# A graph layer and a mixture of experts on one core: single-block teams at the start, a written-out tail, and dense products moved into the first sweep

**Trace summary.** One profiled execution on the slowest core, in us unless ns is written; L12 is line 12 of the kernel. 1 busy time (PEld: TensorE's weight loads), 2 busy tenths in 40 slices (PEclk: granted clock), 3 DMA queues, 4 the chain that ended last, 5 costly groups with the idle time before them and its releaser, 6 DMA issues.

```text
span 428.7 us, 6817 instructions
## 1 busy us (share of the span) xinstructions
PE 368.3 (86%) x2350; PEld 233.7 (55%) x2350; DVE 308.5 (72%) x768; ACT 253.8 (59%) x564; POOL 269.0 (63%) x311
## 2 busy tenths in 40 slices
PE   5879988999999999986754936999999999898764
PEld 4545544555565666644322614767675757564541
DVE  5787837857686997937648774989897888864621
ACT  5868644331115757894957467877868686662210
POOL 5843557777777887777778877787777777200000
PEclk9999989899999999999695996999999999998986
DMA  7801138777777656698665567777677777300100
GB/s 237 297 2 50 69 110 249 223 239 246 230 233 238 185 162 196 198 276 314 193 185 162 165 180 199 220 214 208 215 210 213 214 214 223 110 24 26 50 26 24
DMA packets 32450, 75.37 MB, mean 176 GB/s; under 512 B 10888, under 2 KB 10888, under 8 KB 32416
## 3 DMA queue, kind: packets, MB, share of 16 engines
q0 software_dynamic: 17920, 58.73, 47.0%
q1 hardware_dynamic: 14496, 16.20, 10.9%
HBM read 66.53 MB, written 8.39 MB: 175 GB/s over the span
## 4 chain that ended last, share of the span: by engine, by line
POOL 36%; PE 35%; issue 12%; DVE 6%; ACT 6%; DMA 3%; SPq 1%; POOLq 0%; ACTq 0%; DVEq 0%
POOL rows L480 36%; PE bank L1074 18%; PE bank L1188 8%; PE bank L1145 5%; DMA acc<-in_x_dram 2%; PE bank L1108 1%; DMA rows<-h_dram,at_i 1%; ACT wg_in L680 1%; ACT xn L525 1%; ACT junk L515 1%; DVE sharedT L1006 1%; ACT junk L517 1%; PE bank L1276 1%; ACT ratio_rows L570 1%; DVE wgT L767 1%
## 5 line engine op out<-in xcount | busy, mean ns | idle before, releaser
L480 POOL DMA_INDIRECT rows<-h_dram,at_i x224 | 241.1, 1076 | 74.8 <-issue 67.4
L1188 PE MATMUL bank<-rows,wsel 128*128 128x512 f16 x448 | 122.7, 393 | 11.1 <-DVE rows L875 7.1
L570 ACT ACTIVATE ratio_rows<-rows,ratio 128x512 f16<-128x512 f16 x128 | 81.5, 711 | 28.5 <-DMA rows<-h_dram,at_i 28.4
L1188 PEld LDWEIGHTS bank<-rows,wsel 128*128 128x128 f16 x448 | 60.6, 138 | 51.4 <-issue 14.2
L1074 PE MATMUL bank<-w2s,sharedT 128*128 128x512 f16 x192 | 47.4, 400 | 5.4 <-DVE sharedT L1006 5.4
L1074 PE MATMUL bank<-wgT,xnT 128*128 128x512 f16 x192 | 47.0, 397 | 2.2 <-DVE xnT L780 2.1
L875 DVE TENSOR_TENSOR rows<-rows,ratio_rows 128x2048 f16<-128x2048 f16 x32 | 39.0, 1219 | 10.2 <-ACT ratio_rows L570 10.1
L1145 PE MATMUL bank<-sort_tiles 128*128 128x192 f16 (+1 forms) x256 | 45.1, 341 | 1.1 <-DVE sort_tiles L811 1.1
L1074 PE MATMUL bank<-xnT,w1s 128*128 128x256 f16 (+1 forms) x432 | 45.1, 268 | 0.0
L1074 PEld LDWEIGHTS bank<-xnT,w1s 128*128 128x128 f16 x432 | 40.0, 102 | 5.3
L1145 PEld LDWEIGHTS bank<-sort_tiles 128*128 128x128 f16 x256 | 29.1, 116 | 13.7 <-DVE sort_tiles L811 1.9
(11 more groups left out here) (167 smaller groups left out, 535.6 us busy)
## 6 DMA issues: line engine op xcount, KB each, us to landing
out_dram<-result SPq DMA_DIRECT2D x16, 256.0 KB, 3.6
rows<-h_dram,at_i POOLq DMA_INDIRECT x224, 3.9
acc<-in_x_dram SPq DMA_DIRECT2D x3, 1024.0 KB, 9.2
h_dram<-result SPq DMA_DIRECT2D x8, 256.0 KB, 3.9
h_dram<-sharedT SPq DMA_DIRECT2D x7, 256.0 KB, 3.8
acc<-in_x_dram SPq DMA_DIRECT2D x2, 512.0 KB, 4.1
wg_in<-in_L_gnn_weight_dram SPq DMA_DIRECT2D x1, 1024.0 KB, 7.2
sort_tiles<-in_L_ffn_W_dram SPq DMA_DIRECT2D x4, 256.0 KB, 6.6
```

The costliest lines, as they stand in the source:

```text
L480: g.indirect_dma_start(row_tile(n, t), None, h_dram[0:EARLY * P if c == ONE else N, :], bass.IndirectOffsetOnAxis(ap=at_i[c][:, b, t:t + 1 ...
L570: last = nc.scalar.activation(ratio_rows[:, k % 2, t, :], row_tile(n, sub * TI + t)[:, 0:D], ACT.Copy, scale=ratio[c][:, b, sub * TI + t:s ...
L1188: last = nc.tensor.matmul(out_ap, left, right, start=(first and t == 0 and i == 0), stop=(t == m - 1 and i == len(terms) - 1))
```

**Starting point.**

| what | value |
|---|---|
| time, median of 3 | 434.56 us |
| the profiled execution | 430.45 us, span 428.7 us |
| TensorE matmul busy | 368.3 us (86%) |
| VectorE busy | 308.5 us (72%) |
| GpSimd busy | 269.0 us (63%) |
| ScalarE busy | 253.8 us (59%) |
| GpSimd's indirect DMA issues | 224, 241.1 us |
| chain that ended last | POOL 36%, PE 35%, issue 12%, DVE 6%, ACT 6% |

**Task.**

```python
def _L0_gnn_ref(x, weight, row, col, vals):        # row = src, col = dst
    h = jnp.einsum('nf,ef->ne', x, weight)
    msgs = vals[:, None] * h[col]
    return jax.ops.segment_sum(msgs, row, num_segments=N_NODES)

def _L0_ffn_ref(x, Wg, bg, W1, b1, W2, b2):
    gate_scores = jax.nn.softmax(xt @ Wg + bg, axis=-1)
    topk_scores, topk_idx = jax.lax.top_k(gate_scores, TOP_K)
    topk_scores = topk_scores / jnp.sum(topk_scores, axis=-1, keepdims=True)
    combine = jnp.sum(jax.nn.one_hot(topk_idx, N_EXPERTS) * topk_scores[..., None], axis=1)
    h = jax.nn.gelu(jnp.einsum('td,edf->etf', xt, W1) + b1[:, None, :], approximate=False)
    expert_out = jnp.einsum('etf,efd->etd', h, W2) + b2[:, None, :]
    return jnp.einsum('te,etd->td', combine, expert_out)

x = x + _L0_gnn_ref(_layernorm(x), L0_gnn_weight, src, dst, edge_weight)
x = x + _L0_ffn_ref(_layernorm(x)[None], Wg, bg, W1, b1, W2, b2)[0]
```

**Change tried.** Blocks 0 and 1 become teams of one, so there are ten teams and not nine. The loop over periods is split in three: three first periods with an order of their own, in which the up product of the team before and the down product of the one before that stand ahead of the new messages; the periods 3 to 8 in the order of before; and a tail written out operation by operation. In the tail the norm of block 15 stands ahead of the waits for the down products of blocks 12 and 13, the up product of block 14 ahead of the down product of block 12, and the last team's up product has the two banks of the message sums for itself. The dense products of blocks 0 to 11 leave the second sweep: two a step in the steps 10 to 15 of the first sweep, in banks 6 and 7, each added to `acc` by one more VectorE operation; blocks 12 to 15 keep theirs. The first gathers of TWO wait tile by tile for the slots of ONE, and the ratio and fold of block 0 stand earlier.

The teams, the schedule of the dense products, the banks and the gathers' waits:

```diff
-TEAMS = tuple((b, b + 1) for b in range(0, NB - 2, 2)) + ((NB - 2,), (NB - 1,))
-PERIODS = len(TEAMS) + 2
+TEAMS = ((0,), (1,)) + tuple((b, b + 1) for b in range(2, NB - 2, 2)) + ((NB - 2,), (NB - 1,))
+FILL = 3
+TAIL = len(TEAMS) - 1
...
+DENSE_EARLY = 12
+DENSE_FROM = 10
+
+
+def dense_in(u):
+
+    return range(max(0, u - DENSE_FROM) * 2, min(max(0, u - DENSE_FROM + 1) * 2, DENSE_EARLY))
 
...
+        DENSE_BANK = (6, 7)
...
-            return (14, 15, 16)[b] if b < RING[TWO] else NB + b - RING[TWO] + 1
+            return NB + b - RING[TWO] + 1
...
+        def up_bank(q, i):
+
+            return bank[(SUM_BANK[TWO] if q == TAIL else UP)[i]]
...
-                wait(g, sums_done, slots_free(n))
+                if c == ONE or b >= RING[c]:
+                    wait(g, sums_done, slots_free(n))
                 for t in range(GT[c]):
+                    if c == TWO and b < RING[c]:
+                        g.wait_ge(sums_done, NB - RING[ONE] + (r * GT[c] + t) // GT[ONE] + 1)
...
```

ScalarE at the end of the first sweep:

```diff
+                if u == NB - 1:
+                    split_hi(s_small, 96, gws[:, 0, :, :], gw_in[:, :, :])
+                    split_hi(s_small, 96, b2s[:, :], b2_in[:, :])
+                    a.wait_ge(ratio_made, 1)
+                    a.wait_ge(hot_used, STEPS - 2)
+                    for sub in range(2):
+                        times_ratio(NB, sub)
...
```

ScalarE in the written-out tail (its loop over periods 3 to 8 keeps the order of before):

```diff
+            token_hi(TAIL - 1)
+            team_hi(TAIL - 2)
+            centred_squares(NB - 1)
+            gate_tanh(TAIL - 1)
+            normalised(TAIL)
+            gelu(TAIL - 1)
+            copy_shares(TAIL - 1)
+            token_hi(TAIL)
+            gate_tanh(TAIL)
+            team_hi(TAIL - 1)
+            gelu(TAIL)
+            copy_shares(TAIL)
+            team_hi(TAIL)
...
```

VectorE in the first sweep:

```diff
+                if u == NB - 1:
+                    for sub in range(2):
+                        fold(NB, sub)
                 add_messages(u)
+                for b in dense_in(u):
+                    v.wait_ge(dense_done, b + 1)
+                    nc.vector.scalar_tensor_tensor(acc[:, b, :], bank[DENSE_BANK[b % 2]][:, :], 1.0 / (SC_W * SC_H),
+                                                   acc[:, b, :], ALU.mult, ALU.add).then_inc(dense_read, 1)
                 for i in nodes_in(u):
...
```

VectorE in the first three periods:

```diff
+            for q in range(FILL):
+                now, past, then = team(q), team(q - 2), team(q + 1)
+                token_low(q - 1)
+                share_product(q - 2)
+                team_low(q - 2)
+                two_best(q - 1)
+                make_shares(q - 1)
+                if past:
+                    finish(past[0])
+                if len(now) == 2:
+                    fold(NB + now[1], 0)
+                add_and_mean(now[0])
+                if len(now) == 2:
+                    fold(NB + now[1], 1)
+                    select_next(now[0])
+                else:
+                    scale_and_shift(q)
+                    select_next(now[0])
+                fold(NB + then[0], 0)
+                if len(now) == 2:
+                    add_and_mean(now[1])
+                    scale_and_shift(q)
+                    select_next(now[1])
+                fold(NB + then[0], 1)
...
```

VectorE in the tail:

```diff
+            finish(NB - 5)
+            share_product(TAIL - 2)
+            token_low(TAIL - 1)
+            add_and_mean(NB - 1)
+            team_low(TAIL - 2)
+            two_best(TAIL - 1)
+            scale_and_shift(TAIL)
+            make_shares(TAIL - 1)
+            finish(NB - 4)
+            token_low(TAIL)
+            finish(NB - 3)
+            two_best(TAIL)
+            share_product(TAIL - 1)
+            make_shares(TAIL)
+            team_low(TAIL - 1)
+            share_product(TAIL)
+            finish(NB - 2)
+            team_low(TAIL)
+            finish(NB - 1)
...
```

TensorE:

```diff
+            def dense_product(out, b, alone):
+
+                for i, (half, cols) in enumerate(((0, 0), (0, 1), (1, 0))):
+                    last = nc.tensor.matmul(out[:, :], adj[:, half, b, :], h0[:, cols * D:(cols + 1) * D], start=(i == 0),
+                                            stop=(alone and i == 2))
...
+                for b in dense_in(u):
+                    pe.wait_ge(adj_split, b // TI + 1)
+                    wait(pe, dense_read, b - 1)
+                    dense_product(bank[DENSE_BANK[b % 2]], b, True).then_inc(dense_done, 1)
...
-            def hot_messages(n):
-
-                b = n - NB
-                wait(pe, adj_split, 3 if b == 0 else 4)
-                wait(pe, sums_read, n - 1)
-                out_ap = bank[SUM_BANK[TWO][n % 2]][:, :]
-                for i, (half, cols) in enumerate(((0, 0), (0, 1), (1, 0))):
-                    nc.tensor.matmul(out_ap, adj[:, half, b, :], h0[:, cols * D:(cols + 1) * D], start=(i == 0), stop=False)
-
             def messages_of(b, sub):
 
-                if sub == 0:
-                    hot_messages(NB + b)
-                messages(NB + b, sub, first=False)
+                if sub == 0 and b >= DENSE_EARLY:
+                    pe.wait_ge(adj_split, NB // TI)
+                    wait(pe, sums_read, NB + b - 1)
+                    dense_product(bank[SUM_BANK[TWO][b % 2]], b, False)
+                elif b < 2:
+                    pe.wait_ge(adj_split, NB // TI - 1 + b)
+                messages(NB + b, sub, first=b < DENSE_EARLY)
...
+            for q in range(FILL):
                 now, last, past = team(q), team(q - 1), team(q - 2)
-                if now:
-                    messages_of(now[0], 0)
                 if past:
                     spread_shares(q - 2)
-                for i, b in enumerate(last):
-                    transpose_block(i, b)
-                if now:
-                    messages_of(now[0], 1)
+                if last:
+                    transpose_team(q - 1)
+                    gates(q - 1)
+                    up_product(q - 1)
+                if past:
+                    down_product(q - 2, 0, past[0])
+                messages_of(now[0], 0)
+                if last:
+                    transpose_shares(q - 1)
+                messages_of(now[0], 1)
                 if len(now) == 2:
                     messages_of(now[1], 0)
-                if last:
-                    gates(q - 1)
-                if past and now:
-                    down_product(q - 2, 0, past[0])
+                    messages_of(now[1], 1)
+            for q in range(FILL, TAIL):
+                now, past = team(q), team(q - 2)
+                messages_of(now[0], 0)
+                spread_shares(q - 2)
+                transpose_team(q - 1)
+                messages_of(now[0], 1)
+                if len(now) == 2:
+                    messages_of(now[1], 0)
+                gates(q - 1)
+                down_product(q - 2, 0, past[0])
                 if len(now) == 2:
                     messages_of(now[1], 1)
-                if last:
-                    up_product(q - 1)
-                if past and not now:
-                    down_product(q - 2, 0, past[0])
-                if last:
-                    transpose_shares(q - 1)
+                up_product(q - 1)
+                transpose_shares(q - 1)
                 if len(past) == 2:
                     down_product(q - 2, 1, past[1])
+            messages_of(NB - 1, 0)
+            spread_shares(TAIL - 2)
+            transpose_team(TAIL - 1)
+            messages_of(NB - 1, 1)
+            gates(TAIL - 1)
+            up_product(TAIL - 1)
+            down_product(TAIL - 2, 0, NB - 4)
+            transpose_team(TAIL)
+            transpose_shares(TAIL - 1)
+            down_product(TAIL - 2, 1, NB - 3)
+            gates(TAIL)
+            spread_shares(TAIL - 1)
+            up_product(TAIL)
+            down_product(TAIL - 1, 0, NB - 2)
+            transpose_shares(TAIL)
+            spread_shares(TAIL)
+            down_product(TAIL, 0, NB - 1)
```

More of the change, by code:

```diff
@@ L289, in gnn_moe @@
         hot_src_made, hot_dst_made, hot_w_made = sem("hot_src_made"), sem("hot_dst_made"), sem("hot_w_made")
+        dense_done, dense_read = sem("dense_done"), sem("dense_read")
         hot_used, adj_hi, adj_split = sem("hot_used"), sem("adj_hi"), sem("adj_split")
@@ L356, in folds, with up_part, up_half @@
             return max(0, n - NB) * 2
[L358 to L364, removed]
+        def up_bank(q, i):
+            return bank[(SUM_BANK[TWO] if q == TAIL else UP)[i]]
+        def up_part(q, k, width):
+            return up_bank(q, k // 2)[:, k % 2 * TW:k % 2 * TW + width]
+        def up_half(q, i, width):
+            return up_bank(q, i)[:, :].rearrange("p (k n) -> p k n", k=2)[:, :, 0:width]
         def share_columns(first, width):
@@ L623, in _ @@
                         hot_high(s // GT[HOT])
-                if u == NB - 1:
-                    split_hi(s_small, 96, gws[:, 0, :, :], gw_in[:, :, :])
-                    split_hi(s_small, 96, b2s[:, :], b2_in[:, :])
             def centred_squares(b):
@@ L631, in centred_squares, with token_hi @@
```

(177 more changed lines are left out.)

**Predicted.** GpSimd's gathers were taken to bound both sweeps, with the gain in the tail: 434.56 - 8.5 (tail) + 1 (added VectorE reads, denser first sweep) is about 427; split first waits may return a microsecond, so 426.0 us, range 418.5 to 432.0.

**Outcome.** The kernel now needs 3.5% more time.

The changed kernel takes 448.04 us (median of four runs, 446.27 to 449.76) against 432.86 us before: ratio 1.035, 95% interval 1.027 to 1.043. It is 15 us slower. The profiled execution took 446.27 us, its span is 444.5 us. In the medians and ratios of the experiments, runs over 1.5% above the fastest of their kernel are left out: one of four with the start undone (429.42 us, which is the profiled one), one of ten with the messages first (433.28) and one of thirteen of the kernel before (438.09).

The account below looks back on a forecast made before the run.

Parts of the forecast that it names:

- GpSimd's gathers set the pace of both sweeps: From mid-kernel on, GpSimd's 224 gathers bound both sweeps; freeing TensorE of twelve blocks' dense products was counted as nothing.
- early hole: Idle time early in the kernel that teams of one would fill while GpSimd runs straight through; counted as nothing.
- The other side: Three serial first periods hold blocks 2 and 3's messages; two 6 us gather stalls, 438 us; slower by over 1%: 0.06.
- The early dense products were taken as about 1 us: First sweep: about 1 us taken off the gain for added VectorE reads and the denser sweep.
- The tail was to give 8 to 9 us: From block 15's sums to its down product: earlier rows and less waiting behind block 14 save 8 to 9 us.
- The term that was too large: Tail: with the scale taken first, block 15's normalised rows come near 397 us, some 5 us sooner.
- The second term: Tail: block 15's shares, gelu and spread no longer stand behind block 14's finish, 3 to 4 us more.

**Why the prediction was wrong.**

The prediction was 426.0 us, with 418.5 to 432.0 as its range; measured were 448.0. The main cause: the serial start. With teams of one and the old team's products ahead of the new messages on TensorE, GpSimd stood 9.16 and then 15.74 us without a free row slot, at a point where its gathers set the pace. With the start alone undone the kernel took 422.7 us and had no such wait; with TensorE's order alone changed, the messages first, it took 429.3 us.

- **GpSimd's gathers set the pace of both sweeps, and TensorE's relief does not move them.** Behind the two waits this held. After the change TensorE was busy for 15.0 of the 20 us from 300 to 320 us, where it had been full, and GpSimd issued the same 15 gathers.
- **The teams of one "fill an early hole that GpSimd runs straight through", so nothing was counted for them.** This is the step that failed. GpSimd ran through the hole because it had slack, and that slack was finite and stood in the trace before: the messages of block 1 ended at 217.9 us and the gather that needs their slot started at 230.35; those of block 2 at 236.3 and 244.95. With the new start the messages end at 242.3 and 268.6, 24 and 32 us later, and the gathers start at 242.60 and 268.90, 12 and 24 us later. (The early dense products have a part in this: with them put back, block 1's messages end at 234.5 us, still 17 us later.) The hole is time that a norm and its copies take on the other engines; the new order on TensorE put it ahead of the messages instead of behind them.
- **The other side was named, and mispriced.** The prediction gave this very mechanism as its strongest rival, with two stalls of 6 us and 438 us, and 6% for slower. The stalls were 9.2 and 15.7 us. What it did not count is all that stands in the chain beside the norm: eight ratio activations (5.0 us), two folds, the split of W2 (2.3 us), and an up product of 5.2 us at a granted clock of 0.57, near the lower of its two levels (1.2 GHz of 2.4). Nor did it count that block 0's sums lay finished at 214.55 us and were read at 219.26, because VectorE had the end of the first sweep and the split of W1 (2.28 us) ahead of them. With the messages put first on TensorE alone the waits were 10.0 us together.
- **The early dense products were taken as about 1 us.** With pairs of blocks at the start no larger cost showed: 422.7 us with them (and with the earlier fold of block 0 and the split waits) and 425.1 without, which these runs cannot tell apart. With the serial start they cost 448.0 - 438.7 = 9.3 us, because block 0's messages start 7 us later (210.18 against 203.22), and there was no slack left to take it. The serial start overruns the slack by itself: without the early dense products it costs 438.74 - 425.08 = 13.7 us (the second kernel also lacks the earlier fold and the split waits), and with them 448.0 - 422.7 = 25.3.
- **The tail was to give 8 to 9 us.** The tail alone took the kernel from 431.8 to 425.1 us, 6.7 us, with an interval from 5 to 11; its trace has the down product of block 15 start 22.9 us after the sums where it was 29.8, 6.9 us sooner. The term that was too large is the first. The normalised rows did come 5.1 us after the sums and not 11.1, 6 us sooner where some 5 were forecast, but TensorE could use only 3.3 us of that: block 13's down product (2.75 us) stands ahead of block 15's gates, and after them TensorE waits 1.83 us for VectorE's share product of block 14. The second term, 3 to 4 us because the shares no longer stand behind block 14's finish, measured 3.6: from the up product's start to the down product 10.4 us where it was 14.0.

The Trainium skill, "TensorE: Matmul & The Clock Gate", section "Step-by-step: what each phase is for", says that matmuls stay in program order and that only weight loads are pulled ahead. The trace agrees: block 1's second fold ended at 230.37 us, and its first message matmul started at 238.64, directly behind the up product that had been queued ahead of it.

**What to carry to other kernels.**

When another engine "runs straight through" a gap, measure how much longer the gap may get: find the wait that would bind next (here the ring slot), and set its due time against the end of the work that releases it. In an in-order queue put what frees a shared buffer ahead of what only feeds a later stage, above all while a pipeline fills, and count what every engine has queued in the chain. Price the parts of a change together, since two delays draw on one slack.

**What the runs showed of the hardware that was not expected.**

The serial chain also slows TensorE's own part of it. In 220 to 230 us, with TensorE busy for 1.12 of 10 us, the granted clock was 0.50, the lower of the two levels (1.2 GHz of 2.4). In the changed kernel the up product came first behind this gap, then block 1's messages:

```profile
233.62 5.18 PE L1227 MATMUL bank<-xnT,w1s 128*128 128x128 f16 x48
238.64 1.90 PE L1341 MATMUL bank<-rows,wsel 128*128 128x512 f16 x8
...
240.43 1.90 PE L1341 MATMUL bank<-rows,wsel 128*128 128x512 f16 x8
```

The up product took 5.18 us at a granted clock of 0.52, and the 16 message matmuls 3.7 us at 1.00. With the messages put ahead, the up product took 2.84 us at 1.00, but the 16 message matmuls took 5.28 us at 0.69. So the gap cost its own length and then a slow stretch for whatever stood first behind it: 2.3 us more on the up product, or 1.6 us more on the messages. The other order moved the slow stretch and saved only some 0.7 us of it; most of its gain goes with the waits for row slots, which fell by 14.9 us.
